# G of the first half ahead of the value tiles in a post-norm transformer block, and the values' bias as a load

## The edit

The values' bias comes as 128 equal rows by a load of 128 KB; the product that replicated one row, its copy to SBUF and the three products without a use are gone. TensorE makes G of the first half right after the bias products, by the first two pieces of x (256 columns each) and with the terms of both units interleaved; the four value tiles follow together. The high part of M is copied half by ScalarE and half by VectorE. The second piece of x is loaded ahead of the value weights. Low parts of M come ahead of low parts of x, and the low part of the value weights after the biases. `totals(W1)` moves from ahead of scores(1) to between its halves, and VectorE's sum for it behind the first row maximum.

```diff
-            sp.dma_start(wv_raw[:], w_v).then_inc(wv_loaded, 16)
             load_piece(1)
+            sp.dma_start(wv_raw[:], w_v).then_inc(wv_loaded, 16)
             load_piece(2)
+            sp.dma_start(v_bias[:, 0:D], v_rows).then_inc(bv_loaded, 16)
...
-                pe.wait_ge(bv_loaded, 16)
-                products(ps_bv, [(ones[0:1, :], bv_row[:])]).then_inc(bv_psum, 1)
-                keep_busy(UNTIL_VALUES)
...
+            def first_g():
+                def m_columns(c):
+                    return slice(c * P, (c + 1) * P)
+                for n in range(2):
+                    a, b = PIECES[n]
+                    pe.wait_ge(xt_hi_set, n + 1)
+                    for k in (1, 0):
+                        pe.wait_ge([m_hi_act, m_hi_dve][k], 1)
+                        for c in range(DC):
+                            nc.tensor.matmul(ps_g[c][:, a:b], m_hi[:, k, m_columns(c)], xt_hi[:, k, a:b],
+                                             start=n == 0 and k == 1, stop=False)
+                    for k in (1, 0):
+                        pe.wait_ge(m_lo_set, DC - k)
+                        for c in range(DC):
+                            nc.tensor.matmul(ps_g[c][:, a:b], m_lo[:, k, m_columns(c)], xt_hi[:, k, a:b],
+                                             start=False, stop=False)
+                for n in range(2):
+                    a, b = PIECES[n]
+                    pe.wait_ge(xt_lo_set, n + 1)
+                    for c in range(DC):
+                        last = products(ps_g[c][:, a:b], [(m_hi[:, k, m_columns(c)], xt_lo[:, k, a:b]) for k in range(DC)],
+                                        start=False, stop=n == 1)
+                        if n == 1:
+                            last.then_inc(g_psum, 1)
...
             setup()
-            values(0); values(1)
-            g_unit(0); g_unit(1)
-            values(2); values(3)
+            first_g()
+            for j in range(TPH):
+                values(j)
             scores(0)
-            totals(W1); scores(1)
+            score_half(1, 0); totals(W1); score_half(1, 1)
...
# ScalarE
             def setup():
-                act.dma_start(bv_row[:], v_row).then_inc(bv_loaded, 16)
                 xt_high(0)
+                act.wait_ge(wb_lo_set, 1)
+                nc.scalar.activation(m_hi[:, 0, :], ps_m[:, 0, 0:D], ACT.Copy, scale=SCALE).then_inc(m_hi_act, 1)
+                xt_high(1)
                 act.wait_ge(wv_loaded, 16)
                 nc.scalar.activation(wv_hi[:, :, 0:D], wv_raw[:], ACT.Copy).then_inc(wv_hi_set, 1)
-                act.wait_ge(wb_lo_set, 1)
-                for k in range(DC):
-                    nc.scalar.activation(m_hi[:, k, :], ps_m[:, k, 0:D], ACT.Copy, scale=SCALE).then_inc(m_hi_set, 1)
-                xt_high(1)
                 xt_high(2)
...
# VectorE
-                xt_low(0)
-                dve.wait_ge(bv_psum, 1)
-                nc.vector.tensor_copy(v_bias[:, 0:D], ps_bv).then_inc(bv_set, 1)
-                dve.wait_ge(wv_hi_set, 1)
-                nc.vector.tensor_tensor(wv_lo[:, :, 0:D], wv_raw[:], wv_hi[:, :, 0:D].bitcast(F32),
-                                        ALU.subtract).then_inc(wv_lo_set, 1)
-                for k in range(DC):
-                    dve.wait_ge(m_hi_set, k + 1)
+                nc.vector.tensor_scalar(m_hi[:, 1, :], ps_m[:, 1, 0:D], SCALE, None, ALU.mult).then_inc(m_hi_dve, 1)
+                for k, m_high in ((1, m_hi_dve), (0, m_hi_act)):
+                    dve.wait_ge(m_high, 1)
                     nc.vector.scalar_tensor_tensor(m_lo[:, k, :], ps_m[:, k, 0:D], SCALE, m_hi[:, k, :].bitcast(F32),
                                                    ALU.mult, ALU.subtract).then_inc(m_lo_set, 1)
+                xt_low(0)
                 xt_low(1)
                 dve.wait_ge(bias_psum, 1)
                 dve.wait_ge(dot_psum, 1)
                 nc.vector.tensor_scalar(g_bias[:], ps_bias[:, :, 1], SCALE, None, ALU.mult).then_inc(bias_set, 1)
                 nc.vector.tensor_scalar(v_bias[:, D:D + 1], ps_dot[:, 0:1], SCALE, None, ALU.mult).then_inc(dot_set, 1)
+                dve.wait_ge(wv_hi_set, 1)
+                nc.vector.tensor_tensor(wv_lo[:, :, 0:D], wv_raw[:], wv_hi[:, :, 0:D].bitcast(F32),
+                                        ALU.subtract).then_inc(wv_lo_set, 1)
...
             setup()
-            take_values(0)
-            take_values(1)
             xt_low(2)
             g_low(0)
             g_low(1)
-            take_values(2)
-            take_values(3)
-            abs_sums(W1)
+            for j in range(TPH):
+                take_values(j)
             for j in range(TILES):
                 row_max(j)
                 if j:
                     softmax_sums(j - 1)
+                else:
+                    abs_sums(W1)
                 exp_bias(j)
```

More of the change, by code:

```diff
@@ L19, with postln_block_kernel @@
 W1, W2 = 0, 1
-def postln_block_kernel(nc, x, x_t, w_qk, w_v, v_row, cols, w1_t, w2_t, out):
+def postln_block_kernel(nc, x, x_t, w_qk, w_v, v_rows, cols, w1_t, w2_t, out):
     S, D = x.shape
@@ L54, in postln_block_kernel @@
         b1_col, identity, b2_row = column[:, 0:FC], column[:, FC:FC + P], column[:, FC + P:]
-        v_bias, bv_row = sb("v_bias", [P, DV]), sb("bv_row", [1, D])
+        v_bias = sb("v_bias", [P, DV])
         bqk = sb("bqk", [P, DC])
@@ L127, in postln_block_kernel @@
         ps_g = [psum[:, bank, :] for bank in (4, 5, 7, 6)]
-        ps_bv = psum[:, 3, 0:D]
         ps_dot = psum[:, 2, 2 * DC:2 * DC + 2]
@@ L144, in postln_block_kernel @@
         wv_loaded, bv_loaded, cols_loaded = sem("wv_loaded"), sem("bv_loaded"), sem("cols_loaded")
-        bv_psum, bv_set = sem("bv_psum"), sem("bv_set")
         xt_loaded = [sem(f"xt_loaded{n}") for n in range(len(PIECES))]
@@ L151, in postln_block_kernel @@
         m_psum, bias_psum, dot_psum = sem("m_psum"), sem("bias_psum"), sem("dot_psum")
-        m_hi_set, m_lo_set = sem("m_hi_set"), sem("m_lo_set")
+        m_hi_act, m_hi_dve, m_lo_set = sem("m_hi_act"), sem("m_hi_dve"), sem("m_lo_set")
         wv_hi_set, wv_lo_set, wb_hi_set, wb_lo_set, bias_set = sem("wv_hi_set"), sem("wv_lo_set"), sem("wb_hi_set"), sem("wb_lo_set"), sem("bias_set")
@@ L195, in _ @@
             load_piece(0)
+            load_piece(1)
             sp.dma_start(wv_raw[:], w_v).then_inc(wv_loaded, 16)
-            load_piece(1)
             load_piece(2)
+            sp.dma_start(v_bias[:, 0:D], v_rows).then_inc(bv_loaded, 16)
             sp.dma_start(tern_raw[:, W1, :], w1_t.rearrange("p a b -> p (a b)")).then_inc(tern_loaded[W1], 16)
@@ L257, in values @@
                     pe.wait_ge(wb_hi_set, 1)
-                elif j == 2:
-                    pe.wait_ge(bv_set, 1)
                 elif j == 3:
@@ L282, in g_unit @@
                 pe.wait_ge(xt_hi_set, pieces_for((half + 1) * HALF))
-                if half:
-                    pe.wait_ge(v_taken, TPH + c)
+                pe.wait_ge(v_taken, TPH + c)
                 columns = slice(half * HALF, (half + 1) * HALF)
                 m_c = slice(c * P, (c + 1) * P)
-                for k in range(DC):
-                    if u == 0:
-                        pe.wait_ge(m_hi_set, k + 1)
-                    nc.tensor.matmul(ps_g[u], m_hi[:, k, m_c], xt_hi[:, k, columns], start=k == 0, stop=False)
-                for k in range(DC):
-                    if u == 0:
-                        pe.wait_ge(m_lo_set, k + 1)
-                    nc.tensor.matmul(ps_g[u], m_lo[:, k, m_c], xt_hi[:, k, columns], start=False, stop=False)
+                products(ps_g[u], [(part[:, k, m_c], xt_hi[:, k, columns]) for part in (m_hi, m_lo) for k in range(DC)],
+                         stop=False)
                 pe.wait_ge(xt_lo_set, pieces_for((half + 1) * HALF))
@@ L298, in g_unit, with score_half @@
                          start=False).then_inc(g_psum, 1)
-            def scores(j):
[L301 to L310, removed]
+            def score_half(j, half):
+                rows_j = slice(j * P, (j + 1) * P)
+                if half == 0:
+                    if j % TPH == 0:
+                        pe.wait_ge(g_lo_set, DC * (j // TPH + 1))
+                    if j == 0:
+                        pe.wait_ge(xt_lo_set, len(PIECES))
+                    if j == 1:
+                        pe.wait_ge(v_taken, 4)
+                    if j >= SCORE_PAIRS:
+                        pe.wait_ge(exp_done, j - SCORE_PAIRS + 1)
+                columns = slice(half * HALF, (half + 1) * HALF)
+                last = products(ps_scores(j)[:, half, :], [t for k in range(DC) for t in split_terms(
+                    g_hi[:, k, rows_j], g_lo[:, k, rows_j], xt_hi[:, k, columns], xt_lo[:, k, columns])])
+                if half == NH - 1:
+                    last.then_inc(s_psum, 1)
+            def scores(j):
                 for half in range(NH):
[L312 to L315, removed]
+                    score_half(j, half)
```

(10 more changed lines are left out.)

## The computation

```python
qkv = einsum('bsd,fd->bsf', x, W) + b            # x: 8 x 1024 x 256
q, k, v = split(qkv, 3, axis=-1)
attn = softmax(einsum('bik,bjk->bij', q, k) / 256, axis=1)   # over the queries i
x = layernorm(x + einsum('bij,bjk->bik', attn, v))
h = gelu(x @ ternary(W1).T + b1)                 # 1024 hidden features
x = layernorm(x + h @ ternary(W2).T + b2)
# ternary(w): scale = max(mean|w|, 1e-8), clip(round(w / scale), -1, 1)
```

## Where the time went without the edit

| | |
|---|---|
| median of 2 runs | 106.7 us (105.94 to 107.46) |
| profiled execution, its own time | 106.09 us |
| its span, slowest core | 104.3 us (cores 103.7 to 104.3) |
| PE (TensorE) busy | 98.0 us, 94% |
| DVE (VectorE) busy | 78.9 us, 76% |
| ACT (ScalarE) busy | 60.0 us, 58% |
| POOL (GpSimd) busy | 33.8 us, 32% |
| chain of waits | PE 77%, DVE 7%, POOL 5%, issue 3%, DMA 3% |
| waits of PE longer than 0.15 us | 1.1 us at the start, 0.2 for x, 0.2 for g_lo, 0.2 for wqk |

### One profiled run, no edit

How to read it: one execution, slowest core, us unless ns; L and a number is a source line. 1 busy time by engine, 2 the same in 40 slices (tenths; PEclk the granted TensorE clock), 3 DMA queues, 4 the chain that set the end, 5 groups by cost and what they waited for, 6 DMA issues and landing times.

```text
span 104.3 us, 1603 instructions; the slowest of 8 cores (103.7 to 104.3 us)
## 1 busy us (share of the span) xinstructions
PE 98.0 (94%) x546; PEld 84.6 (81%) x546; DVE 78.9 (76%) x169; ACT 60.0 (58%) x101; POOL 33.8 (32%) x64
## 2 busy tenths in 40 slices
PE   5999999999999999999999999999999999999920
PEld 5778887888888888888887889787888988899910
DVE  1019854589799999999889986979888768686761
ACT  4026469599994897986900424347898466832000
POOL 0000000006332334432931836862292250304240
PEclk9999999999999999999999999999999999999996
DMA  2999999600000000000000000000000002001122
GB/s 29 249 236 332 298 303 379 168 0 0 0 3 0 0 0 0 9 0 0 0 0 0 0 0 6 3 0 0 0 0 0 0 6 82 19 3 46 55 101 101
DMA packets 2314, 6.33 MB, mean 61 GB/s; under 512 B 257, under 2 KB 642, under 8 KB 2050
## 3 DMA queue, kind: packets, MB, share of 16 engines
q1 hardware_dynamic: 2304, 6.23, 19.8%
q10 hardware_dynamic: 2, 0.00, 0.0%
HBM read 5.18 MB, written 1.05 MB: 60 GB/s over the span
## 4 chain that ended last, share of the span: by engine, by line
PE 77%; DVE 7%; POOL 5%; issue 3%; DMA 3%; ACT 1%; POOLq 1%; DVEq 0%; ACTq 0%
PE psum L217 58%; PE psum L351 7%; POOL rstd L830 3%; PE psum L350 3%; PE psum L236 3%; DMA wqk<-in_w_qk 3%; PE psum L295 2%; PE psum L291 2%; DVE stats L694 1%; DVE x L690 1%; DVE x1t_lo L717 1%; DVE x L680 1%; PE psum L347 1%; PE psum L373 1%; POOL shift L834 1%
## 5 line engine op out<-in xcount | busy, mean ns | idle before, releaser
L351 PE MATMUL psum<-v_hl,p_hi 128*128 128x512 f32 x56 | 20.0, 395 | 0.0
L816 POOL TENSOR_TENSOR v_scaled<-v_f,p_rsum 128x256 f32<-128x256 f32 x8 | 6.9, 858 | 27.4 <-DVE p_rsum L667 26.9
L350 PE MATMUL psum<-v_hl,p_lo 128*128 128x256 f32 x56 | 15.7, 280 | 0.0
L495 ACT ACTIVATE x<-x,shift,rstd 128x256 f32<-128x256 f32 x10 | 6.0, 601 | 16.3 <-POOL shift L834 16.3
L512 ACT ACTIVATE p_f<-psum,column 128x512 f32<-128x512 f32 x16 | 10.8, 690 | 4.2 <-PE psum L217 4.1
L217 PE MATMUL psum<-xt_hi,g_lo 128*128 128x512 f32 x32 | 12.8, 400 | 0.2 <-DVE g_lo L629 0.2
L217 PE MATMUL psum<-xt_hi,g_hi 128*128 128x512 f32 x32 | 12.5, 392 | 0.0
L217 PE MATMUL psum<-xt_lo,g_hi 128*128 128x512 f32 x32 | 12.5, 390 | 0.0
L351 PEld LDWEIGHTS psum<-v_hl,p_hi 128*128 128x128 f32 x56 | 10.5, 188 | 2.1
L830 POOL TENSOR_TENSOR rstd<-mean_var,neg_half 128x1 f32<-128x1 f32 x16 | 10.3, 641 | 6.1 <-DVE mean_var L698 6.0
L480 ACT ACTIVATE p_f<-psum,s_bias 128x1024 f32<-128x1024 f32 x8 | 8.9, 1115 | 5.3 <-DVE s_bias L662 5.2
(11 more groups left out here) (97 smaller groups left out, 221.8 us busy)
## 6 DMA issues: line engine op xcount, KB each, us to landing
tern_raw<-in_w_t SPq DMA_DIRECT2D x2, 1024.0 KB, 11.7
x<-in_x SPq DMA_DIRECT2D x2, 512.0 KB, 14.6
out<-x SPq DMA_DIRECT2D x3, 256.0 KB, 2.4
wqk<-in_w_qk SPq DMA_DIRECT2D x2, 257.0 KB, 3.6
p_f<-in_x_t SPq DMA_DIRECT2D x2, 256.0 KB, 5.9
p_f<-in_x_t SPq DMA_DIRECT2D x1, 512.0 KB, 7.8
wv_raw<-in_w_v SPq DMA_DIRECT2D x1, 256.0 KB, 5.9
out<-x SPq DMA_DIRECT2D x2, 128.0 KB, 1.8
```

The costliest lines, as they stand in the source:

```text
L350: nc.tensor.matmul(*low, start=False, stop=False)
L351: last = nc.tensor.matmul(*high, start=False, stop=j == TILES - 1)
L816: nc.gpsimd.tensor_tensor(v_scaled[:], v_f[:, j, 0:D], p_rsum[:, j:j + 1].broadcast_to([P, D]), ALU.mult).then_inc(v_scaled_set, 1)
```

## Expected

The prediction took TensorE, busy 94% of the span, to bound the kernel. Scores starting near 14.7 instead of 16.09 us save 1.4 us: 106.7 - 1.4 = 105.3 us, taken as 105.2 us, range 103.9 to 106.8 us.

## Measured

New time over old: 0.9885, so faster.

| | before | changed |
|---|---|---|
| median of all timed executions | 107.43 us (18) | 105.39 us (19) |
| lowest | 105.94 us | 104.87 us |
| ratio, 95% interval | | 0.9885 (0.985 to 0.992) |
| profiled execution, its own time | 106.09 us | 105.83 us |
| spans of the cores in it | 103.7 to 104.3 us | 101.9 to 104.0 us |

The change made the kernel 1.15% faster, 1.2 us of about 106. The two medians differ by 2.0 us because they count every execution; the ratio compares only those that no slower state of the chip had disturbed. In the profile of the changed kernel one core, number 4, stands out with 104.0 us; the other seven take 101.9 to 103.1 us.

The account below looks back on a forecast made before the run.

Parts of the forecast that it names:

- TensorE bounds the kernel, so 1.39 us of work removed is 1.39 us gained: Between M and the value tiles: TensorE, busy 94%, loses the one-row product (0.62 us) and products without a use (0.77 us).
- The 0.18 us of wait that the prediction counted: TensorE's only wait between its last product of M (7.6 us) and first scores (16.09 us), for the low part of G.
- The granted clock is full, so time goes only with TensorE's work or its last wait: TensorE's clock was already full, so only less TensorE work or moving its last 0.18 us wait could save time.
- G by pieces takes about as long as in wide units: G on TensorE: twice the products of half the width, about the same time, ending near 11.6 us.
- The scores start near 14.7 us instead of 16.09, set by the third piece of x: ScalarE copies the piece from 10.92 us (1.06 us), then G's high parts; VectorE's low parts end about 14.7 us.
- All 1.4 us reach the end: Behind the first scores TensorE waits for almost nothing; first maximum, exponential and thresholds shift with the scores, by 1.4 us.
- the way to the other side: Late feed-forward weights or pieces make TensorE wait 3 us or more before scores(1) and value tile 4: 109 us.

## Looking back

### Why the time came as predicted, and which step was wrong

The forecast was 105.2 us from 1.4 us of gain; measured were 105.39 us and 1.2 us. The sum held, its reason only in part. **The main cause of the gain is that two parts work together:** taking away 1.39 us of filler on TensorE (the one-row product and three products that nobody reads), and the new order, in which G, whose inputs come early, fills the place. With the new order alone and the filler kept, the kernel gained 0.31% (ratio 0.9969). With the filler removed in the old order it lost 1.36% (1.0136). Both together gave 0.95% in the same job (0.9905) and 1.15% in the first measurement (0.9885).

- **TensorE bounds the kernel, so 1.39 us of work removed is 1.39 us gained.** This step failed, for a reason that the trace before already held. The 0.18 us of wait that the prediction counted is that of core 1, where M ended last of the eight cores (7.56 us; the others 6.08 to 7.13). On five other cores the first value product ran 0.1 us after ScalarE had the high part of the value weights: there the filler covered a wait for a load. With the filler removed in the old order, TensorE stood idle for up to 1.86 us at that place, and on cores that kept their clock the 1.39 us gave only 0.5 us (median span 103.7 to 103.2 us). In the new order, where the next products do not need the value weights, the same removal gave 0.7 us.
- **The granted clock is full, so time goes only with TensorE's work or its last wait.** This failed too, and would have misled most had the order not changed: without the filler the clock did not stay full. With the filler removed in the old order 23 of 56 core records had a mean clock of 0.985 or less, with a median span of 105.1 us beside 103.2 for the others, and in the profile the granted clock fell to 0.50 (1.2 GHz) on three cores after waits of 0.5, 0.9 and 1.3 us. Six products without a use put back brought the ratio to 1.0016 and left 2 such records of 96. The Trainium skill, "TensorE: Matmul & The Clock Gate", section "What's actually happening", says that "the default state is throttled, and activity releases the throttle". By that rule, the trace agrees on those three cores, 1.00 while products followed each other and 0.50 behind the gap; on two other cores of the same execution the clock stayed at 1.00 behind waits of 1.38 and 1.86 us.
- **G by pieces takes about as long as in wide units.** Nearly. With its inputs there (new order, filler kept) the 24 products of 256 columns took 2.9 us against 2.8 us for the twelve of 512 columns; on the slowest core of the changed kernel they took 3.2 us, from 7.95 to 11.16. G needs M and the first pieces of x and not the value weights. With the filler gone, the clock held in this order: 0 of 48 records low in one job and 2 of 152 in the first measurement, against 23 of 56 in the old order. Which part of the new order keeps the clock was not tested: one core waited 1.14 us for x and still had 1.00.
- **The scores start near 14.7 us instead of 16.09, set by the third piece of x.** Right in mechanism on five of the eight cores of the changed kernel, where TensorE waits 0.25 to 1.14 us for the low part of G and the scores start 3.7 us after ScalarE begins on the piece. The median start was 14.4 us, and 15.37 us on the slowest core, because the piece reached ScalarE at 11.67 us there and not at 10.92. With the third piece taken behind G on ScalarE and VectorE, that wait was gone on all eight cores and the ratio was 0.9871.
- **All 1.4 us reach the end.** Nearly. From the first scores to the attention mix the changed kernel takes 28.5 us against 28.2: 0.3 us come back, 0.2 of them at the sum for W1's scale, which now stands behind a row maximum of 1.23 us on VectorE.
- **Loads come late and TensorE waits 3 us or more before the second tile of scores** (the way to the other side). It did not happen: ahead of the first scores the changed kernel's eight cores wait 0 to 1.9 us for x or the low part of G, 0.8 us in the mean (0.4 us before, for the value weights and the low part of G), and none waits before the second tile. The danger lay in the old order, in the wait for the value weights, and what made that cost more than the removal saved was the clock.

That the total came so close is in part luck. The removed 1.39 us and the 1.4 us between 16.09 and 14.7 us were read on one core, the one that had hardly a wait. Over the eight cores TensorE took 9.0 us in the mean from the last product of M to the scores before, 8.25 us with the order alone, and 8.0 us in the changed kernel (7.4 us in the later job): what the removal did not give, the waits that the order took away made up for.

### What to carry to other kernels

Products without a use can do two things, as here: they cost time where real work could stand, and they cover a wait and keep the clock up where none can. So before deleting them, look for the operand that the next real product waits for; if it comes later than TensorE is free, move work whose operands are there into the place in the same change. Look for that operand on every core: the core whose own work ends last shows the wait least (0.18 us on core 1 here, 0.4 us in the mean of all eight). And test the deletion alone: here it lost 1.4% where the whole change gained 1%.

### What the runs showed of the hardware that was not expected

- Short waits were enough for the clock to fall. In the profile of the kernel with the removals alone, in the old order, cores 1, 2 and 3 waited 0.93, 0.51 and 1.31 us at about 8 us and had a granted clock of 0.50 afterwards; cores 6 and 7 of the same execution waited 1.86 and 1.38 us and kept 1.00. With three products without a use put back, seven cores waited 0.48 to 1.12 us and all kept 1.00. So the length of the wait alone does not decide it; what does was not settled here.
- One core with a low clock is enough to set the time, which is that of the slowest core: the stretch at half speed lasted some 3 us, from 9.0 to 12.2 us on core 3, and the span of that core was 104.8 us beside a median of 103.2 for records whose clock held.
- The same load ends at different times on different cores: in one execution of the changed kernel ScalarE, waiting for the third piece of x on both, began on it at 9.78 us on core 5 and at 11.67 us on core 4.
